# Two expert layers: gate and up products as three float32r products, with weights split on the chip

### What is the reference?

```python
scores = xf @ gate_w.T
ew, ei = jax.lax.top_k(scores, TOP_K)
ew = jax.nn.softmax(ew, axis=-1)
x1 = jax.nn.silu(jnp.einsum('td,ehd->teh', xf, w_gate))
x3 = jnp.einsum('td,ehd->teh', xf, w_up)
expert_out = jnp.einsum('teh,edh->ted', x1 * x3, w_down)
...
routed = jnp.einsum('te,ted->td', comb, expert_out)
shared = jax.nn.silu(xf @ sh_gate.T) * (xf @ sh_up.T) @ sh_down.T
sgate = jax.nn.sigmoid(xf @ se_gate_w.T)
return (routed + sgate * shared).reshape(Bb, Tt, Cc)
```

### What does the change do?

The gate and up products of the experts go from float32 to `split_products`: high rows by high weights, low rows by high weights and high rows by low weights, all float32r. During the shared expert the gate and up weights come to SBUF in 32 chunks per layer (one k of one expert each); ScalarE copies a chunk to its high part, VectorE subtracts it for the low part, and both parts are stored to DRAM. In `ffn0` (`LO_KEPT`) both parts of all experts are loaded into SBUF for the expert stage. In `ffn1` only the high parts are kept, and ScalarE's queue loads the low parts of the tile's expert for each tile, into a ring of two. Only expert 0 is loaded ahead in `ffn0`, experts 0 and 1 in `ffn1`. The turned rows of a tile are split as well (`rows_turned`, `rows_lo`). The ring and some tiles of the expert stage now lie over `h` in SBUF, so ScalarE and VectorE wait for stores of `h` (`hst`) ahead of the first tile. Semaphores are shared by the two layers, with offsets (`t0`, `c0`, ...).

```diff
+    def load_parts(sp, e):
+        sp.dma_start(exp[:, e, 0:DAT].bitcast(F32), pd[e, :, 0:DAT]).then_inc(e_in[e], 16)
...
+    def load_raw(sp, e, k, u):
+        sp.dma_start(raw[:, u, :], d[name + "_gate_up"][e, :, k, :]).then_inc(raw_in[u], 16)
...
+        def keep(b, s, e):
+            u = s % SLOTS
+            sp.wait_ge(plr, c0 + chunk_at(b, s) + 1)
+            k = s % KD
+            sp.dma_start(pd[e, :, :].rearrange("p (x w) -> p x w", x=2)[:, :, k * KW:(k + 1) * KW], part[:, u].bitcast(F32)).then_inc(part_st[u], 16)
...
+        for u in range(SLOTS):
+            sp.wait_ge(part_st[u], slot0[u] + 16 * len(range(u, KD, SLOTS)))
+        load_parts(sp, 0)
+        steps(last, PER * (last - 1))
+        parts_kept(sp)
+        if not LO_KEPT:
+            load_parts(sp, 1)
+            load_down(sp, 1)
...
         sp.wait_ge(dn, NSH * T)
-        for e in range(2, NE):
-            load_expert(sp, e, e_in[e // 2])
+        for e in range(1 if LO_KEPT else 2, NE):
+            load_parts(sp, e)
+            load_down(sp, e)
...
+                elif what == "part":
+                    if m < chunks_in(b):
+                        v.wait_ge(phr, c0 + chunk_at(b, m) + 1)
+                        v.tensor_tensor(part[:, m % SLOTS, 1], raw[:, m % SLOTS], part[:, m % SLOTS, 0], ALU.subtract).then_inc(plr, 1)
...
+        def rows_lo(t, u):
+            v.wait_ge(txr, t0 + t + 1)
+            v.tensor_tensor(xgT[:, u, 1].rearrange("p k n -> p (k n)"), ps[:, 4, :], xgT[:, u, 0].rearrange("p k n -> p (k n)"), ALU.subtract).then_inc(txl, 1)
...
-        tiles_1_on(v, lambda t, u: (hidden(t, u), out_rows(t - 1, 1 - u), hidden_turned(t, u)))
+        tiles_1_on(v, lambda t, u: (hidden(t, u), rows_lo(t + 1, 1 - u), out_rows(t - 1, 1 - u), hidden_turned(t, u)))
...
+                elif what == "part":
+                    if m < chunks_in(b):
...
+                        s.activation(part[:, x, 0], raw[:, x], ACT.Copy).then_inc(phr, 1)
...
+        def lo_of(t, u):
+            if LO_KEPT:
+                return
+            e = s.value_load(eti[0:1, bass.ds(t, 1)], min_val=0, max_val=NE - 1)
+            if not early(t):
+                s.wait_ge(eg, t0 + t - 1)
+            s.dma_start(ring[:, u].bitcast(F32), pd[e, :, GW:2 * GW]).then_inc(lo_in[u], 16)
...
+        s.wait_ge(hst[0], h0[0] + 3 * 16)
+        if not LO_KEPT:
+            s.wait_ge(rt, ROUTED)
+            parts_kept(s)
+        lo_of(0, 0)
+        lo_of(1, 1)
...
-        tiles_1_on(s, lambda t, u: (silu(t, u), rows_turned(t + 1, 1 - u)))
+        tiles_1_on(s, lambda t, u: (lo_of(t + 1, 1 - u), silu(t, u), rows_turned(t + 1, 1 - u)))
...
         def gate_up(n, u):
...
+            if not LO_KEPT:
+                t.wait_ge(lo_in[u], 16 * (halves(n) + 1))
...
-                for k in range(KD):
-                    mm = t.matmul(ps[:, u, 0:2 * F], xgT[:, u, k], exg(e, k, 0, 2 * F), start=(k == 0), stop=(k == KD - 1))
+                mm = split_products(ps[:, u, 0:KW], lambda k, x: xgT[:, u, x, k], lambda k, y: weights(y, k, 0, KW), KD)
             else:
                 for j in range(2):
-                    for k in range(KD):
-                        mm = t.matmul(ps[:, 2 * u + j, 0:F], xgT[:, u, k], exg(e, k, j * F, F), start=(k == 0), stop=(k == KD - 1))
+                    mm = split_products(ps[:, 2 * u + j, 0:F], lambda k, x: xgT[:, u, x, k], lambda k, y: weights(y, k, j * F, F), KD)
```

More of the change, by code:

```diff
@@ L753, in by_sequence, with ffn_layer @@
     return rows[0:NTOK, :].rearrange("(b s) d -> s b d", s=SEQ)
-def ffn_layer(nc, sem, sb, ps, d, dram, g, name, F, NSH, before):
+def ffn_layer(nc, sem, sb, ps, d, dram, g, name, F, NSH, before, layer):
     hb, ident, norm = g.h, g.ident, g.norm
@@ L769, in ffn_layer @@
     GW, DW = KD * 2 * F, NF * D
-    EW = GW + DW
+    LO_KEPT = layer == 0
+    DAT = 2 * GW if LO_KEPT else GW
+    EW = DAT + DW
     SGW = KD * 2 * SF
+    KW = 2 * F
+    CHUNKS, SLOTS, PER = NE * KD, 3 if LO_KEPT else 2, 3 if LO_KEPT else 1
     ex = g.experts[:, 0:NE * EW].rearrange("p (e w) -> p e w", e=NE)
-    exg, exd = (lambda e, k, j, w: ex[:, e, k * 2 * F + j:k * 2 * F + j + w]), (lambda e, f, r: ex[0:r, e, GW + f * D:GW + (f + 1) * D])
+    exp = g.expert_parts[:, 0:NE * EW].rearrange("p (e w) -> p e w", e=NE)
+    exd = (lambda e, f, r: ex[0:r, e, DAT + f * D:DAT + (f + 1) * D])
+    split_at = g.y_at - SLOTS * 2 * KW
+    assert EW <= split_at
+    part = Arena(g.split_parts, split_at, g.split_at).take(SLOTS, 2, KW)
     r = Arena(g.rounded, g.y_at, g.y_at)
@@ L786, in ffn_layer @@
     sil, silc = w.take(2, QC), w.take(RC)
[L787 to L790, removed]
+    raw = Arena(g.high, w.at - 2 * QC - RC + NTOK, g.high_at).take(SLOTS, KW)
+    kept = Arena(g.held)
+    if LO_KEPT:
+        xgT = g.rows_parts[layer].rearrange("p (u x k n) -> p u x k n", u=2, x=2, k=KD)
+        kept.at = 2 * 2 * KD * P
+        esil, ehid, ehT = kept.take(2, F), kept.take(2, F), kept.take(2, NF, P)
+    else:
+        ring = g.lo_ring[:, 0:2 * GW].rearrange("p (u w) -> p u w", u=2)
+        xgT = g.rows_parts[layer].rearrange("p (u x k n) -> p u x k n", u=2, x=2, k=KD)
+        b = Arena(g.high, g.xn_at + NE * EW + 2 * 2 * KD * P, g.high_at)
+        esil, ehid, ehT = b.take(2, F), b.take(2, F), b.take(2, NF, P)
+        assert b.at <= g.xn_at + EXPERTS
+        kept.at = 3 * 4 * D
+    ey = kept.take(2, D)
+    a = Arena(g.high, g.xn_at + EXPERTS, g.high_at)
+    at_xg = a.at
     xg = a.take(2, D)
+    once = Arena(g.high, at_xg + 2 * P, g.high_at)
+    lg, oh0, oh1, t8, mm8 = (once.take(T, NE) for _ in range(5))
+    assert once.at <= a.at
     wr = a.take(KD, NE + 1)
-    lg, oh0, oh1, t8, mm8 = (a.take(T, NE) for _ in range(5))
     sg, m1, m2, wt = a.take(T), a.take(T), a.take(T), a.take(2, T)
@@ L823, in ffn_layer @@
[L823 to L830, removed]
+    sig = g.signals
+    raw_in, part_st, phr, plr = sig["raw_loaded"], sig["parts_stored"], sig["part_hi"], sig["part_lo"]
+    e_in, lo_in, g_in, yst = sig["expert_loaded"], sig["lo_loaded"], sig["rows_gathered"], sig["e_out_stored"]
@@ new lines, in ffn_layer @@
+    tx, txr, txl = sig["rows_turned"], sig["rowsT_hi"], sig["rowsT_lo"]
+    eg, esr, ehr = sig["e_gate_up"], sig["e_silu"], sig["e_hidden"]
+    th, thr = sig["e_hidden_turned"], sig["e_hiddenT_ready"]
+    ed, eyr = sig["e_down"], sig["e_out_ready"]
+    hst = sig["h_stored"]
+    t0 = NTILE * layer
+    c0 = CHUNKS * layer
+    slot0 = [16 * len(range(u, CHUNKS, 3)) * layer for u in range(3)]
+    e0 = 16 * 2 * layer
+    h0 = (3 * 16 * layer, 2 * 16 * layer)
+    LOADED = e0 + 16 * (1 + (WD - 1))
@@ L831, in load_block, with load_down, dst @@
+    def load_down(sp, e):
+        def dst(r, f0, f1):
+            return ex[r, e, DAT + f0 * D:DAT + f1 * D].rearrange("p (f n) -> p f n", n=D)
         full = NF if FR[-1] == P else NF - 1
-        sp.dma_start(dst_d(slice(0, P), 0, full), d[name2 + "_down"][b, 0:full * P, :].rearrange("(f p) n -> p f n", p=P)).then_inc(s, 16)
+        sp.dma_start(dst(slice(0, P), 0, full), d[name + "_down"][e, 0:full * P, :].rearrange("(f p) n -> p f n", p=P)).then_inc(e_in[e], 16)
         if full < NF:
-            sp.dma_start(dst_d(slice(0, FR[-1]), full, NF), d[name2 + "_down"][b, full * P:F, :].unsqueeze(1)).then_inc(s, 16)
@@ L836, in load_expert, with chunks_in @@
-    def load_expert(sp, e, s):
-        load_block(sp, name, ex[:, e, 0:GW], lambda r, f0, f1: ex[r, e, GW + f0 * D:GW + f1 * D].rearrange("p (f n) -> p f n", n=D), e, s)
+            sp.dma_start(dst(slice(0, FR[-1]), full, NF), d[name + "_down"][e, full * P:F, :].unsqueeze(1)).then_inc(e_in[e], 16)
+    def load_parts(sp, e):
+        sp.dma_start(exp[:, e, 0:DAT].bitcast(F32), pd[e, :, 0:DAT]).then_inc(e_in[e], 16)
+    def chunks_in(b):
+        if not isinstance(b, int):
+            return KD * PER
+        return max(0, min(KD * PER, CHUNKS - KD * PER * (b - 1))) if b else 0
@@ L839, in sync, with chunk_at, slot_count, parts_kept @@
+    def chunk_at(b, s):
+        return KD * PER * (b - 1) + s
+    def slot_count(b, s):
+        return KD * PER // SLOTS * (b - 1) + s // SLOTS
+    def load_raw(sp, e, k, u):
+        sp.dma_start(raw[:, u, :], d[name + "_gate_up"][e, :, k, :]).then_inc(raw_in[u], 16)
+    def parts_kept(eng):
+        for u in range(SLOTS):
+            eng.wait_ge(part_st[u], slot0[u] + 16 * len(range(u, CHUNKS, SLOTS)))
     def sync(sp):
@@ L865, in sync @@
         sp.wait_ge(turned, T)
-        for e in range(2):
-            load_expert(sp, e, e_in[0])
+        load_down(sp, 0)
+        for c in range(SLOTS):
+            load_raw(sp, c // KD, c % KD, c)
         sp.wait_ge(wlr, 2)
@@ L877, in more, with steps @@
             shared(b)
-        with sp.Fori(3, NSH) as b:
-            more(b)
-        sp.wait_ge(e_in[0], 2 * 16 * WD)
+        def steps(b, first):
+            n = chunks_in(b)
+            for s in range(n):
+                e = first + s // KD
+                keep(b, s, e)
```

(138 more changed lines are left out.)

39 lines of the change are left out of this document (17 added, 22 removed).

### Where does the old version spend its time?

How to read it: one execution, slowest core, us unless ns; L and a number is a source line. 1 busy time by engine, 2 the same in 40 slices (tenths; PEclk the granted TensorE clock), 3 DMA queues, 4 the chain that set the end, 5 groups by cost and what they waited for, 6 DMA issues and landing times.

```text
span 1692.9 us, 19080 instructions
## 1 busy us (share of the span) xinstructions
PE 1463.3 (86%) x6021; PEld 1007.2 (59%) x6022; DVE 795.4 (47%) x1658; ACT 311.9 (18%) x575; POOL 380.3 (22%) x302
## 2 busy tenths in 40 slices
PE   0293758999899999389996999999999899999994
PEld 0292325788444444247774788888888665666562
DVE  7895387555222222654448754555555422222221
ACT  1021213121111111232222311121111111111110
POOL 0370420620144443001110260000000023333321
PEclk9999888999999999599998999999999999999997
DMA  2276004210955554500000610000100494333334
GB/s 52 62 118 123 0 0 158 93 33 28 332 95 94 88 89 70 173 1 1 1 1 25 240 46 19 19 19 19 37 19 0 173 303 70 66 63 67 63 61 125
DMA packets 73761, 128.86 MB, mean 76 GB/s; under 512 B 28784, under 2 KB 32752, under 8 KB 71280
## 3 DMA queue, kind: packets, MB, share of 16 engines
q1 hardware_dynamic: 53616, 86.20, 16.4%
q0 software_dynamic: 20096, 42.02, 14.0%
HBM read 81.86 MB, written 47.50 MB: 76 GB/s over the span
## 4 chain that ended last, share of the span: by engine, by line
PE 82%; DVE 10%; DMA 2%; issue 2%; SPq 1%; ACT 1%; POOL 0%; POOLq 0%; DVEq 0%; ACTq 0%
PE ps L1317 20%; PE ps L1254 12%; PE ps L1367 11%; PE ps L1384 10%; PE ps L1363 8%; PE ps L1728 5%; PE ps L402 3%; PE ps L1352 2%; PE ps L511 2%; DVE held L455 2%; PE ps L1375 1%; DMA h_rows<-moe_scratch 1%; PE ps L1753 1%; PE ps L730 1%; PE ps L1700 1%
## 5 line engine op out<-in xcount | busy, mean ns | idle before, releaser
L1317 PE MATMUL ps<-moe_rounded 128*128 128x512 f32 (+2 forms) x1800 | 383.3, 359 | 0.0
L1317 PEld LDWEIGHTS ps<-moe_rounded 128*128 128x128 f32 x1800 | 310.4, 188 | 54.8
L1094 DVE SCALAR_TENSOR_TENSOR held<-ps,moe_scratch,held 128x512 f32<-128x512 f32 (+1 forms) x255 | 183.6, 747 | 206.3 <-PE ps L1254 206.2
L1254 PE MATMUL ps<-moe_rounded 128*128 128x512 f32 (+3 forms) x885 | 234.5, 390 | 8.6 <-DVE moe_rounded L1076 3.3
L1169 POOL DMA_INDIRECT moe_scratch<-xn_rows,moe_scratch x80 | 78.3, 978 | 564.7 <-PE ps L1352 551.9
L1367 PE MATMUL ps<-moe_experts,moe_scratch 128*128 x640 | 196.1, 459 | 1.4 <-ACT moe_scratch L1235 0.9
L1384 PE MATMUL ps<-moe_experts,moe_scratch 128*128 (+1 forms) x400 | 185.3, 593 | 2.5 <-DVE moe_scratch L1117 2.3
L1254 PEld LDWEIGHTS ps<-moe_rounded 128*128 128x128 f32 (+2 forms) x885 | 145.6, 170 | 60.7 <-DVE held L1094 10.6
L1178 POOL DMA_INDIRECT h_rows<-moe_scratch x80 | 126.6, 1583 | 234.9 <-DVE moe_scratch L1110 148.8
L1104 DVE TENSOR_TENSOR moe_scratch<-moe_scratch,ps 128x256 f32<-128x256 f32 (+1 forms) x80 | 37.7, 471 | 277.6 <-ACT moe_scratch L1241 277.6
L1367 PEld LDWEIGHTS ps<-moe_experts,moe_scratch 128*128 128x128 f32 x640 | 118.4, 190 | 61.1 <-issue 1.9
(11 more groups left out here) (273 smaller groups left out, 1422.7 us busy)
## 6 DMA issues: line engine op xcount, KB each, us to landing
moe_experts<-in_ffn_gate_up SPq DMA_DIRECT2D x8, 1408.0 KB, 15.5
xn_rows<-moe_xn SPq DMA_DIRECT2D x2, 4096.0 KB, 13.2
moe_experts<-in_ffn_gate_up SPq DMA_DIRECT2D x8, 1024.0 KB, 12.4
moe_experts<-in_ffn_down SPq DMA_DIRECT2D x16, 512.0 KB, 14.2
h_rows<-held SPq DMA_DIRECT2D x8, 1024.0 KB, 4.1
moe_scratch<-in_ffn_sh_gate_up SPq DMA_DIRECT2D x15, 512.0 KB, 3.5
out<-h_rows SPq DMA_DIRECT2D x4, 1032.0 KB, 9.8
tokens<-sb SPq DMA_DIRECT2D x64, 64.0 KB, 2.3
```

What stands on the lines that cost most here:

```text
L1094: v.scalar_tensor_tensor(out=hb[0:rows, t, :], in0=ps[0:rows, 4 + r % 3, :], scalar=sg[0:rows, t:t + 1], in1=hb[0:rows, t, :], op0=ALU.mul ...
L1254: mm = t.matmul(out, lhs(k, x), rhs(k, y), start=(k == 0 and i == 0), stop=(k == ks - 1 and i == 2))
L1317: mm = t.matmul(unit_banks(unit)[j], weights(k, x, j), xT[y][:, k, unit_cols(unit)], start=(k == 0 and i == 0), stop=(k == KD - 1 and i == 2))
```

### How long did it take before?

| | before |
|---|---|
| median of 3 runs | 1695.65 us (1695.30 to 1696.42) |
| the profiled execution's own time | 1694.68 us |
| its span | 1692.9 us |
| mean granted TensorE clock | 0.966 |
| TensorE busy (matmuls) | 1463.3 us, 86% |
| VectorE busy | 795.4 us, 47% |
| ScalarE busy | 311.9 us, 18% |
| GpSimd busy | 380.3 us, 22% |
| DMA, mean | 128.86 MB, 76 GB/s |
| expert stage of `ffn0`, first gate product to the last one's start | 434 to 673 us |
| expert stage of `ffn1`, the same | 1343 to 1662 us |

### What was expected?

TensorE was taken to bound the kernel where the change acts; 58 us off it and 28 us of added costs gave -30 us, so 1666 us, with 1636 to 1698 us in 8 cases of 10.

### Did it help?

New time over old: 1.0132, so slower.

The changed kernel takes 1718.73 us (median of 6 runs, 1715.51 to 1721.01) against 1696.04 us for the kernel before beside it: a ratio of 1.0132, 95% interval 1.0119 to 1.0145, so 1.3% slower. The profiled execution took 1712.33 us, at the low end, with a span of 1710.4 us, 17.5 us over the span before. The traces therefore place 17.5 of the 22.7 us between the medians. The profiled executions of the kernels under Experiments lie elsewhere in their ranges (those of `no_split0` and `two_chains` at the high end), so differences by spans and by medians need not agree.

A forecast was written before the change was run, and what follows sets the result against it.

The forecast's parts named there:

- TensorE's saving: Expert gate and up products as three float32r products each: 35 us less in the first layer, 33 in the second, 58 taken.
- The step that failed first: Gate and up products taken to sit on the path, 146.5 us in the first layer and 196.1 us in the second.
- the sum: Whole kernel: 58 us off TensorE against 28 us of added costs, -30 us in all.
- VectorE's new subtraction: Expert stages: one more VectorE subtraction per tile ahead of its products, 5 us added.
- Splits of weights: Under the shared experts: 64 splits of weights on ScalarE and VectorE, 5 us of waits allowed.
- First tile and stream: First tile waits for stored rows of h and its low parts, 5 us; second layer's stream of low parts, 13 us.
- the stream itself would fit: Second layer: 1.44 MB per tile lifts the DMA share to about 0.90, fitting except while six experts' weights load.
- the way to end slower: Second layer's transfers delay one another, tile 9 us not 8: 40 us more against 25 won, near 1711 us; slower 0.14.

The follow-up runs named there:

- no_split0: Changed kernel without the first layer's weight splitting, its expert stage loading both halves from the raw weights; ratio 0.9977 against the kernel before.
- two_chains: Changed kernel with the first layer's odd-tile accumulating stores sent to a second DRAM tensor, each awaiting the store two before; ratio 0.9975 against the kernel before.

### Why was the prediction wrong?

**TensorE's saving was right.** Three float32r products for each float32 one were to take about 58 us off TensorE. The steady tile of the second layer fell from 8.08 to 7.22 us (34 us for 40 tiles). In the first layer it fell from 6.06 to 5.37 us (28 us) once the accumulating stores no longer held it. That is 62 us. The tiles before stand in the chain of waits of the kernel before (start, length, what), two tiles of the first layer and one of the second:

```profile
561.60 3.70 PE ps L1363 x8
...
573.71 3.69 PE ps L1363 x8
...
1398.95 4.74 PE ps L1367 x16
...
1407.03 4.74 PE ps L1367 x16
```

The second layer's tile after is the distance of these two in TensorE's timeline:

```profile
1501.85 0.41 PE L1387 MATMUL ps<-moe_expert_parts,moe_rows_parts 128*128 x1
...
1509.07 0.41 PE L1387 MATMUL ps<-moe_expert_parts,moe_rows_parts 128*128 x1
```

What ate the saving was in the main two costs in the first layer, of about equal weight in the kernel's time: a chain of stores behind TensorE, and the splitting of the weights ahead of the expert stage. With the chain cut in two alone the kernel took 0.9975 of the time before, with the splitting left out alone 0.9977, with both 0.9901 (1679.31 us), against 1.0132 for the change as it stands.

**The step that failed first: that the first layer's products were the path, so that all of their saving would arrive.** That was read from rows of the second layer. In the first layer's expert stage the accumulating stores form a chain: each waits for the last to land. Undisturbed, that is 4.8 us of landing and about 0.8 us between, 5.58 us a tile, only half a microsecond under the old tile of 6.06. TensorE's shorter tile ran into it. Worse, a chain with no slack passes on every disturbance: the first four stores, beside 18 MB of weights (parts and down weights), landed in 8.5 to 11.8 us. With the stores in two chains (odd tiles' to a second tensor, so left out of the result), and nothing else changed, the stage took 233.3 rather than 261.6 us, and the kernel 27 us less by the ratios. These 28 us are the largest cost seen in one stage, and the sum had no term for them; its 5 us for VectorE's new subtraction met 2.9 us of waits.

On the cause of the stretch the Trainium skill bears: "DMA: Bandwidth & Descriptors", section "Queues, rings and completion order", says that each DMA engine takes turns between the queues that have work for it. By that, a store of GpSimd's queue shares the engines with the weights on SyncE's. The trace agrees as far as it goes, with stores of the same kind at 8.5 to 11.8 us beside the loads and 4.8 after them; no run here shows the turns themselves.

**Splits of weights: 5 us of waits allowed for both layers, 17 to 20 measured in the first.** What cost was their place: ScalarE meets a chunk whose load could start only when the slot before it was split, waits up to 4.5 us (47 us in 19 waits), and holds back the shared expert's own steps. Without the splitting the expert stage started at 436.6 rather than 454.2 us. With the chunk steps only moved later in the order it started at 444.1. The second layer's shared expert has 11 blocks instead of 4 and takes 4 chunks in a block rather than 12; there the stretch up to its last store of h did not grow (650.5 against 650.3 us).

**First tile and stream: 5 + 13 us allowed, about 27 measured.** The second layer's first product comes 13.3 us after the last store of h is issued, 12.1 more than before: the wait for stored rows over which the ring lies ends 2.0 us after that issue, and the first low parts land 9.6 us after theirs. From there 334.2 less 34 would be 300 us for the stage, and it took 315.1. The next two loads of low parts land in 11.2 and 13.3 us beside the expert loads, and TensorE waits 3.1 and 4.3 us for them. As much again is lost at a lower granted clock: the 24 products behind the three waits took 6.00, 6.78 and 6.26 us at granted clocks of 0.66, 0.57 and 0.62, against 3.87 us at 1.00, which is 7.4 us in all. These costs are read from the trace; of them only the second and third load's were taken away by a run. That the stream itself would fit, at a DMA share of about 0.90, was right: it was 0.91 with TensorE fully busy, and leaving the stream out left the later tiles at 7.22 us.

**The sum.** 62 us won; 20 lost ahead of the first expert stage, 32 in it (28 of them shown by the two chains), 12 and 15 at the start of the second: 79 against 62, about the 17.5 us of the spans. That transfers would hold one another up was named as the way to end slower, but placed in the second layer's steady tiles, where it did not happen; that its 1711 us come within 8 us of the measured time is luck. The remaining 5 us between the spans and the medians may lie in the second layer: from its last store of h to the first output store four other traces, with that layer unchanged, take 4 to 5 us longer, its stores in a chain there too; no second trace of the changed kernel shows it. Open as well is the part of the first start that moving the chunks did not bring back.

### What carries over to other kernels?

Before a saving on the busiest engine is counted, work out the period of the next chain of the same stage, from its issue and landing times: a serial accumulating store of 5.58 us under a tile of 6.06 leaves half a microsecond, whatever TensorE saves. Bytes that a busy share says will fit still cost where a chain without slack waits for transfers beside them; here spreading the loads over the stage did not help (9 us more), but a second chain did (27 us less). Side work put into the order of an engine that takes its steps one after another is priced by whether its load has landed when it is reached.

### What was not expected of the hardware?

The DMA queues fed TensorE without a gap at a share of 0.91 and 274 GB/s, so a share near 1 is not by itself a stall. The same traffic took the slack of the stores beside it, which landed in 5.5 to 6.6 us rather than 4.4 to 5.0 with the stream left out. A plain wait costs twice: after TensorE's idle stretches the granted clock of a window fell to 0.84 at 494 to 514 us and to 0.50, the lower of its two levels (1.2 and 2.4 GHz), at 1370 to 1380 us. Even after a wait of 3.1 us the next 24 products ran at a mean of 0.57 and took 6.78 us, against 3.87 us at the full clock.
